# A four-batch transformer block on one core: extra buffers for the first batch's numerators and expert weights, both heads' late scores in one step, and a new static order

## The edit

- The first batch has six numerator places instead of four, and the product with the values runs two pairs of units behind instead of one. The two extra places lie in buffers of B that are not in use yet.
- The first batch has seven places for expert weights instead of four, the extra ones also in B's arena.
- B's two score steps of a tile become one: it takes two banks, writes the mask into both, and issues the products of the two heads by turns. The second step keeps its place in the order for the other engines, but holds no TensorE work.
- RUNS is another order.

```diff
@@ -299,38 +299,37 @@
 RUNS = """
-F156 M2 F1 M1 F1 M2 F1 M4 F2 M1 F2 M1 F2 M1 F4 M5 F1 M1 F2 M1 F1 M2 F2 M3
-F4 M4 F5 M2 F8 M3 F4 M2 F1 M2 F3 M5 F1 M2 F1 M1 F1 M1 F1 M1 F6 M3 F5 M2
...
+F156 M2 F1 M2 F1 M1 F2 M2 F3 M8 F2 M1 F5 M1 F7 M7 F2 M3 F2 M1 F4 M2 F7 M4
+F1 M1 F2 M2 F1 M7 F14 M1 F2 M4 F2 M1 F1 M3 F6 M1 F2 M1 F2 M1 F7 M1 F2 M1
...
+B1 M2 B1 M1 B212
 """
@@ -360,6 +359,8 @@
         return ["D"] if n in ("toT", "h", "GT", "b2", "lqk", "lkv", "lv", "ls", "lo", "loT", "lwo", "sT", "lM", "rk", "eo") else []
+    if n == "s":
+        return ["B", "B"] if rest[2] == 0 else []
     return ["B"] if n not in ("in", "fin") else []
@@ -382,7 +383,7 @@
         summed = summed or (who, b, *label) == ("F", B - 1, "pv_last", 1)
-        for kind in kinds(who, label):
+        for turn, kind in enumerate(kinds(who, label)):
             left[kind] -= 1
@@ -391,8 +392,11 @@
                 back = {"s": 2, "p": 2, "o": 3, "t": 1}
+                rest = label[1:]
                 if n in back:
                     rest = (rest[0], rest[1] - back[n], *rest[2:])
+                if n == "s":
+                    rest = (*rest[:2], turn)
                 t.add(slots, b, "f" + n, *rest)
@@ -549,9 +553,11 @@
         fqT = carve(ba, [128, 4, 128])
+        fkT_at = ba[1]
         fkT = carve(ba, [128, 4, 2, 2, 64])
         U = carve(ba, [128, 3, 512])
-        GL = [carve(ba, [128, 512]) for i in range(2)]
+        GL_both = carve(ba, [128, 1024])
+        GL = [GL_both[:, 512 * i:512 * i + 512] for i in range(2)]
 
@@ -631,6 +637,21 @@
             raw[n] = carve(ba, shape)
+
+        more_w = [carve(ba, [128, ROW]) for _ in range(3)]
+        assert ba[1] * 4 <= fkT_at * 4
+        more_p = [U[:, 0:2, :].rearrange("p a b -> p (a b)"), GL_both]
+
+        def weight_places(b):
+            return W12 + (more_w if b == 0 else [])
+
+        def weights_in(b, j):
+
+            n = len(weight_places(b))
+            return j % n, sum(len(range(j % n, SLOTS, len(weight_places(q)))) for q in range(b) if j % n < len(weight_places(q))) + j // n + 1
+
+        def numerator_places(b):
+            return P + (more_p if b == 0 else [])
 
@@ -711,10 +732,11 @@
 
-                def load_experts(i):
-                    for j in range(2 * i, min(2 * i + 2, SLOTS)):
+                def load_experts(b, js):
+                    for j in js:
                         e = sp.value_load(expert[0:1, j:j + 1], min_val=0, max_val=E - 1)
-                        sp.dma_start(W12[j % WRING], A["W12"][bass.ds(e, 1)].rearrange("o p n -> (o p) n")).then_inc(sg(f"w_in{j % WRING}"), 16)
+                        k = weights_in(b, j)[0]
+                        sp.dma_start(weight_places(b)[k], A["W12"][bass.ds(e, 1)].rearrange("o p n -> (o p) n")).then_inc(sg(f"w_in{k}"), 16)
 
@@ -738,17 +760,17 @@
                         sp.wait_ge(sg("experts"), b + 1)
-                        for i in range(WRING // 2):
-                            load_experts(i)
+                        ahead = len(weight_places(b))
+                        load_experts(b, range(ahead))
                         yield middle_at(b, "sT", 0)
...
                             yield middle_at(b, "eo", i)
-                            if i + WRING // 2 < PAIRS:
+                            if 2 * i + ahead < SLOTS:
                                 read(sp, b, "eo", i)
-                                load_experts(i + WRING // 2)
+                                load_experts(b, range(2 * i + ahead, min(2 * i + ahead + 2, SLOTS)))
                             if i % 2:
@@ -833,6 +855,7 @@
                     o = slot(b, "O", half, g)
+                    places = numerator_places(b)
                     if kc >= 4 * half:
@@ -840,7 +863,7 @@
                         for jp in range(2):
-                            pb = P[(2 * pair + jp) % PRING].rearrange("p (j n) -> p j n", j=2)
+                            pb = places[(2 * pair + jp) % len(places)].rearrange("p (j n) -> p j n", j=2)
                             ct = 2 * r + jp
@@ -875,7 +898,7 @@
 
-                    lag = None
+                    lag, behind = [], 2 if b == 0 else 1
                     for n_, (g, kc, jp) in enumerate(attention_units(half)):
@@ -894,11 +917,12 @@
                         if jp == 1:
-                            if lag is not None:
-                                values(b, half, *lag)
-                            lag = (g, kc, pair)
+                            if len(lag) == behind:
+                                values(b, half, *lag.pop(0))
+                            lag.append((g, kc, pair))
                     yield front_at(b, "pv_last", half)
-                    values(b, half, *lag)
+                    for late in lag:
+                        values(b, half, *late)
 
@@ -1063,10 +1087,10 @@
                         for j in range(2 * i, min(2 * i + 2, SLOTS)):
-                            loads = (SLOTS - j % WRING + WRING - 1) // WRING
-                            pe.wait_ge(sg(f"w_in{j % WRING}"), 16 * (loads * b + j // WRING + 1))
+                            k, loads = weights_in(b, j)
+                            pe.wait_ge(sg(f"w_in{k}"), 16 * loads)
                             for c in range(HC):
-                                ins = pe.matmul(p[:, j % 2, c, :], W12[j % WRING][:, 128 * c:128 * c + 128],
+                                ins = pe.matmul(p[:, j % 2, c, :], weight_places(b)[k][:, 128 * c:128 * c + 128],
                                                 xsT[j // 8 % 2][:, 128 * (j % 8):128 * (j % 8) + 128], start=True, stop=True)
@@ -1078,7 +1102,7 @@
                                 ins = pe.matmul(p[:, 128 * (j % 2):128 * (j % 2) + 128], hbuf[i % 2][:, j % 2, c, :],
-                                                W12[j % WRING][:, HF + 128 * c:HF + 128 * c + 128], start=(c == 0), stop=(c == HC - 1))
+                                                weight_places(b)[weights_in(b, j)[0]][:, HF + 128 * c:HF + 128 * c + 128], start=(c == 0), stop=(c == HC - 1))
                         ins.then_inc(filled(b, "eo", i), 1)
@@ -1237,26 +1261,30 @@
 
-                def score_step(b, l, t, r):
-                    p = fill(pe, b, "fs", l, t, r)
-                    pe.matmul(p.rearrange("p (a b) -> p a b", b=128), win[:, min(t, 1), :],
-                              identb[:, :].unsqueeze(1).to_broadcast([128, 4, 128]),
-                              start=True, stop=False, skip_group_check=True)
+                def score_step(b, l, t):
+
+                    ps = [fill(pe, b, "fs", l, t, r) for r in range(2)]
+                    for p in ps:
+                        pe.matmul(p.rearrange("p (a b) -> p a b", b=128), win[:, min(t, 1), :],
+                                  identb[:, :].unsqueeze(1).to_broadcast([128, 4, 128]),
+                                  start=True, stop=False, skip_group_check=True)
                     is_free(pe, b, "ft", l, t, 1)
...
                     s = t % 2
-                    rr = slice(64 * r, 64 * r + 64)
                     for c in range(4):
...
                             ww = slice(64 * w, 64 * w + 64)
-                            if w:
-                                keys = kb[rr, s:s + 3:2, :]
-                            else:
-                                keys = kb[rr, 1:3, :] if s else kb[rr, 0:4:3, :]
-                            ins = pe.matmul(p[ww, 128 * c:128 * c + 128].rearrange("p (a b) -> p a b", a=2), fqT[rr, c, ww], keys,
-                                            start=False, stop=True, skip_group_check=True)
-                    ins.then_inc(filled(b, "fs", l, t, r), 1)
+                            for r, p in enumerate(ps):
+                                rr = slice(64 * r, 64 * r + 64)
+                                if w:
+                                    keys = kb[rr, s:s + 3:2, :]
+                                else:
+                                    keys = kb[rr, 1:3, :] if s else kb[rr, 0:4:3, :]
+                                ins = pe.matmul(p[ww, 128 * c:128 * c + 128].rearrange("p (a b) -> p a b", a=2), fqT[rr, c, ww], keys,
+                                                start=False, stop=True, skip_group_check=True)
+                                if c == 3 and w == 1:
+                                    ins.then_inc(filled(b, "fs", l, t, r), 1)
 
@@ -1297,9 +1325,9 @@
                         for r in range(2):
-                            if scores:
-                                yield back_at(b, "s", l, i, r)
-                                score_step(b, l, i - 2, r)
+                            if scores and r == 0:
+                                yield back_at(b, "s", l, i, 0)
+                                score_step(b, l, i - 2)
                             if fresh:
@@ -1373,10 +1401,11 @@
                         p = read(act, b, "S", half, g, kc, jp).rearrange("p (j n) -> p j n", j=2)
-                        if k >= PRING:
-
```

(45 more changed lines are left out.)

## The computation

```python
x = L0_attn_hidden                                   # (4, 1024, 128) float32
x = layernorm(x + L0_attn(x))                        # stream F: global causal attention, then local windows of 32
x = layernorm(x + L0_ffn(x))                         # stream M: 2 of 8 experts for each token
x = layernorm(x + L1_attn(x))                        # stream M: linear attention
x = layernorm(x + L1_ffn(x))                         # stream B: two layers of the block below
...
# L0_attn, global part: 16 heads of 8, 4 key heads
probs = softmax(where(causal, q @ k.T / sqrt(8), -1e30)); o = probs @ v
...
# L0_ffn
h = gelu(einsum('bsf,efh->bseh', x, W1) + b1)        # E = 8, hidden 512
expert_out = einsum('bseh,ehf->bsef', h, W2) + b2
out = einsum('bsef,bse->bsf', expert_out, selected)  # two gates of a token are not zero
...
# L1_ffn, two layers; 8 heads of 64, windows of 64 that look one window back
q, k = rotary_xpos(l2norm(q) * qs, l2norm(k) * ks)
sim = einsum('bhwid,bhwjd->bhwij', 8 * q, k)
attn = softmax(where(mask, -max, sim)); o = attn @ v
x = x + o @ wo
x = x + (a * gelu(g)) @ w2 + b2                      # a, g = layernorm(shift(x)) @ w1 + b1
```

## Baseline

| | us |
|---|---|
| time before, median of 3 | 2121.96 (2120.88 to 2123.11) |
| profiled execution, its own time | 2120.55 |
| its span in the profile | 2118.8 |
| TensorE (PE) busy | 1676.3 (79%) |
| ScalarE (ACT) busy | 1227.0 (58%) |
| VectorE (DVE) busy | 1106.9 (52%) |
| GpSimd (POOL) busy | 782.4 (37%) |

### Profiler output for the unedited kernel

The page is one execution under the profiler, slowest core; times in us unless marked ns, Lnnn a source line. Parts: engine busy times, 40 slices in busy tenths (PEclk is TensorE's granted clock), DMA queues, the critical chain, the costliest instruction groups (busy, mean ns, idle before and its releaser), DMA issues.

```text
span 2118.8 us, 37408 instructions
## 1 busy us (share of the span) xinstructions
PE 1676.3 (79%) x13911; PEld 1084.7 (51%) x13911; DVE 1106.9 (52%) x2039; ACT 1227.0 (58%) x2809; POOL 782.4 (37%) x654
## 2 busy tenths in 40 slices
PE   3866377697896889889787887889797885788786
PEld 2214354333564666553464666544574674556563
DVE  4114600146874644665868444664866343565573
ACT  3663256354663788648564786469554663256572
POOL 2430412334533345336425245255406233153450
PEclk7787677777897999889998998899999998789997
DMA  4000123201111333001002342010003341010110
GB/s 148 1 1 1 58 88 110 68 5 58 36 27 60 100 112 97 22 19 35 21 9 88 107 120 74 1 28 23 17 7 102 114 134 39 5 43 24 29 25 10
DMA packets 64213, 109.52 MB, mean 52 GB/s; under 512 B 12463, under 2 KB 37283, under 8 KB 63907
## 3 DMA queue, kind: packets, MB, share of 16 engines
q1 hardware_dynamic: 58339, 98.23, 15.8%
q0 software_dynamic: 4096, 8.40, 1.3%
q10 hardware_dynamic: 1600, 0.52, 0.1%
HBM read 74.40 MB, written 15.93 MB: 43 GB/s over the span
## 4 chain that ended last, share of the span: by engine, by line
PE 47%; DVE 18%; ACT 14%; issue 9%; POOL 5%; DMA 4%; another core or an unknown queue 1%; SPq 1%; ACTq 0%; DVEq 0%; POOLq 0%
PE PX L845 5%; PE PX L1069 4%; PE PX L1237 4%; PE PX L1170 3%; PE PX L1257 3%; ACT back_arena L1545 3%; ACT front_arena L1380 3%; PE PX L1080 3%; PE PX L1191 3%; PE PX L893 2%; POOL front_arena L2249 2%; ACT middle_arena L1493 2%; DMA middle_arena<-in_W 2%; PE PX L1293 2%; PE PX L1181 1%
## 5 line engine op out<-in xcount | busy, mean ns | idle before, releaser
L1380 ACT ACTIVATE front_arena<-PX 128x1024 f32<-128x1024 f32 (+3 forms) x384 | 294.2, 821 | 120.5 <-PE PX L893 103.5
L2249 POOL TENSOR_TENSOR front_arena<-front_arena,tri 128x256 f32<-128x256 f32 x256 | 197.2, 786 | 408.3 <-ACT front_arena L1380 407.7
L2312 POOL TENSOR_TENSOR back_arena<-back_arena 128x512 f32<-128x512 f32 x128 | 189.7, 1486 | 375.3 <-DVE back_arena L2108 375.0
L1237 PE MATMUL PX<-wqkv,hT 128*128 128x512 f32 x384 | 220.2, 667 | 27.0 <-ACT back_arena L1545 16.7
L845 PE MATMUL PX<-front_arena 128*32 128x512 f32 (+3 forms) x1536 | 193.0, 579 | 55.1 <-POOL front_arena L2249 37.7
L1545 ACT ACTIVATE back_arena<-PX,fnm 128x128 f32<-128x128 f32 x512 | 181.7, 374 | 85.4 <-DVE fnm L2115 83.0
L2317 POOL TENSOR_TENSOR fy<-fm,minus_half 128x16 f32<-128x16 f32 x64 | 191.9, 2998 | 58.4 <-DVE fm L2131 56.6
L2115 DVE TENSOR_REDUCE fnm<-PX 128x4 f32<-128x512 f32 x128 | 88.3, 690 | 152.9 <-PE PX L1257 136.2
L893 PE MATMUL PX<-front_arena 32*128 32x512 f16 (+3 forms) x768 | 122.5, 366 | 25.9 <-ACT middle_arena L1493 10.6
L1257 PE MATMUL PX<-back_arena 64*64 64x128 f32 x2048 | 142.7, 279 | 0.2 <-ACT back_arena L1583 0.2
L1939 DVE COPY middle_arena<-PX 128x256 f32<-128x256 f32 (+1 forms) x48 | 19.8, 413 | 233.5 <-PE PX L1080 233.5
(11 more groups left out here) (294 smaller groups left out, 3493.9 us busy)
## 6 DMA issues: line engine op xcount, KB each, us to landing
W<-in_W SPq DMA_DIRECT2D x48, 514.0 KB
middle_arena<-in_W SPq DMA_DIRECT2D x44, 514.0 KB
back_arena<-back_arena SPq DMA_DIRECT2D x128, 128.0 KB, 2.4
xpos<-x_tables SPq DMA_DIRECT2D x64, 128.0 KB, 2.1
y_rows<-middle_arena SPq DMA_DIRECT2D x20, 256.0 KB, 5.5
middle_arena<-x_rows SPq DMA_DIRECT2D x8, 512.0 KB, 4.3
x_tables<-back_arena SPq DMA_DIRECT2D x1, 2048.0 KB, 8.3
out_y<-Nb SPq DMA_DIRECT2D x64, 32.0 KB, 1.6
```

The lines of the kernel that those rows point to most:

```text
L1237: pe.matmul(p, hT[:, 128 * i:128 * i + 128], wqkv[:, l, c:c + 512], start=True, stop=True).then_inc(filled(b, "f" + n, l, i), 1)
L1380: act.activation(pb[:, :, 0:n], p[:, :, 0:n], ACT.Exp, scale=INV_SQRT_HD).then_inc(freed(b, "S", half, g, kc, jp), 1)
L2249: pool.tensor_tensor(pb, pb, tri[:, :].unsqueeze(1).to_broadcast([128, 2, 128]), ALU.mult).then_inc(sg("masked"), 1)
L2312: pool.tensor_tensor(T1[k % 2][:, hs, :], T1[k % 2][:, hs, :], T2[:, hs, :], ALU.add).then_inc(sg("rot"), 1)
```

## On the chip

Faster: a run takes 2.7% less time than it did.

The changed kernel takes 2066.39 us (median of 9 runs, 2057.97 to 2076.74) against 2123.34 us (10 runs). The ratio is 0.9729, 95% interval 0.9706 to 0.9753: faster by about 57 us. The profiled execution was one of the longer ones, with a span of 2076.1 us, 42.7 us under that of before. So the two profiles show 43 of the 57 us; where the other 14 lie they cannot say.

The account below looks back on a forecast made before the run. The prediction took TensorE, busy 169.40 of 200 us, to bound the stretch where late scores mix with other streams. It summed 25 (mixed scores) + 4 (last stretch) + 13 (numerators) + 10 (weights) = 52 us, so 2070 us, range 2038 to 2103.

Parts of the forecast that it names:

- The weights' term: First batch: seven expert places hide part of 13.7 us of weight waits and similar ones beside them; 10 us counted.
- The numerators' term: First batch: six numerator places and values two pairs behind loosen ScalarE's 30.1 us wait for score products; 13 us counted.
- the overlap: B's score step: products of two heads, in different halves of the array's rows, overlap in one span of about 1.1 us.
- the price on TensorE: B's score step: both heads take about 1.65 us instead of 2.66, 64 us less over 64 tiles.
- the share that reaches the end: Mixed stretches, about 48 tiles: half of the TensorE time saved on scores is on the path, 25 us.
- its strongest way to lose: Float32 products do not overlap, first head's scores come 1 us later, key projection waits for their bank: about 2140 us.
- it can give back several us: The new order: it can give back several us anywhere; no term in the sum.
- The last stretch: B's scores at the end: VectorE waits for GpSimd's roots before the second head's maximum, so 4 of 16 us counted.

## Looking back

### Why the prediction of the time was right and most of its terms were wrong

**The main cause is the three extra places for expert weights in the first batch.** The forecast was 2070 us and the kernel takes 2066. But the forecast put 29 of its 52 us on the joint score step, 13 on the numerators and 10 on the weights. With the weight places taken back alone the changed kernel took 2127.36 us, 1.0042 of the kernel before: without them the rest of the change is worth nothing in sum. With the weight and numerator places alone the kernel took 2073.38 us, 0.979 of before.

**The weights' term was too small.** Weight and numerator places alone, in the old order, brought 43 us. About 14 of them are there at the first expert product (261 instead of 274 us), where the numerators have done their part, which leaves about 29 where 10 were forecast; the stretch from the first expert product to the last shrank from 125 to 94 us. Taking the weight places out of the changed kernel cost about 66 us (0.9729 to 1.0042 of before). The forecast counted 10 us out of the waits for weights that it saw, 13.7 us for one group of buffers and 7.2 beside it for the others. In that stretch TensorE's idle time fell by 18.7 us, so nearly all of these waits went, and its busy time fell by another 12.3 us, which the sum did not have. That is the clock: with the waits the granted clock of the stretch was 0.77, so the work between them was slow too. The Trainium skill, in "TensorE: Matmul & The Clock Gate", Part 1, says that the throttled state is the default and activity releases it. The trace agrees: with TensorE idle for 38.1, 19.4 and 9.6 us of the stretch (before, places alone, all of the change) the granted clock was 0.77, 0.84 and 0.92. What is won there reaches the end: with the places alone B's first score step came at 487 us instead of 528, and those 41 us were still there at the end. The new order, which puts fewer of the next batch's steps between the expert products, brings the stretch down to 68 us (with 66 of 555 records moved behind it), but 17 us of that come back in the next stretch, which takes up those steps at a clock of 0.71.

**The numerators' term held.** The last score product of the first batch's global attention started at 129 instead of 143 us, 14 us earlier, where 13 were forecast; in the four other kernels with six places it started at 126 to 128 us, in the two others with four at 144 and 145.

**The score step: the overlap was right, the price on TensorE was right, the share that reaches the end was wrong.** That float32 products of the two halves of the rows overlap was inferred from two half-precision products, and it holds: 32 records take 1.10 us, as 16 did in 1.09, and the step 1.55 us where 1.65 was forecast. (The Trainium skill, in "TensorEngine Tiling (Array Packing)", Key Properties, says that different tiles can run in parallel; this agrees.) The step that failed is the next one: half of what TensorE saves in the tiles that run beside the other streams was counted as time won, 25 us, because TensorE was busy 169 of 200 us there. That busy share was taken for a bound by TensorE's amount of work. It is not one. In the mixed stretch (from B's first score step to M's last product) the joint step saved 51.9 us of TensorE work in the new order and shortened the stretch by 10 us; in the old order it made the stretch 38 to 40 us longer. In the whole kernel the joint step is worth about 14 us in the new order (0.9796 without it, 0.9729 with it).

**What takes it back is the banks.** B has three banks in turn. The joint step takes two at once, and the key projection and then the values stand, in TensorE's fixed order, behind the exponentials that must empty them. With the joint step alone the kernel before took 2159.81 us, 1.5% longer: three waits for a bank held by ScalarE grew from 19.7 to 66.0 us in the mixed stretch. The forecast had named this wait, of the key projection for a bank, in its strongest way to lose (about 2140 us), but only for the case that the products do not overlap; it came although they do. The Trainium skill warns in "TensorEngine Tiling (Array Packing)", PSUM Bottleneck, that the copy out of PSUM may become the limit when tiling speeds up TensorE; here it was that the banks were held, not a busier ScalarE (828.8 us busy against 832.2). No run gave B a fourth bank, so the banks as the cause rest on these waits, which the last column below has for every kernel: 43 to 66 us with the joint step, 17 to 20 without.

**The order was missing from the sum, and it goes with the joint step.** The forecast said of it only that it can give back several us. Alone it took 2159.85 us, 1.0159 of before; with the order of before in its place the changed kernel took 2106.53 us, 0.9912. All kernels by parts, as ratios to the kernel before, beside the length of the mixed stretch and the three waits for banks in it:

| extra places | joint scores | new order | ratio | mixed stretch, us | waits for banks, us |
|---|---|---|---|---|---|
| no | no | no | 1 | 1311 | 19.7 |
| yes | no | no | 0.9790 | 1305 | 18.2 |
| no | yes | no | 1.0148 | 1351 | 66.0 |
| no | no | yes | 1.0159 | 1328 | 17.8 |
| yes | yes | no | 0.9912 | 1343 | 63.7 |
| yes | no | yes | 0.9796 | 1329 | 17.2 |
| numerators only | yes | yes | 1.0042 | 1311 | 45.3 |
| yes | yes | yes | 0.9729 | 1319 | 43.2 |

In the mixed stretch the joint step costs 38 to 40 us in the old order, and saves 10 in the new one (1329 to 1319), where the three waits are some 20 us shorter; the new order costs 17 to 24 us there without the joint step. The lengths are of one execution each. On top of the places joint step and order bring 0.9790 to 0.9729, about 13 us; the two intervals (0.9759 to 0.9820 and 0.9706 to 0.9753) lie close beside each other, so this part is small and not sharply known, and the profiled executions do not show it (spans of 2071.2 and 2076.1 us, the second from an execution 12 us above the median).

**The last stretch gave nothing.** 4 us were counted for B alone at the end; it took 278 us instead of 279, with 17.9 us less TensorE work. VectorE there still waits for GpSimd's root (1.38 us at 1983.90) before the second head's maximum.

So the sum was right by luck: two errors cancelled. The places alone brought 43 us where 13 + 10 = 23 were forecast, 20 too few; the joint step and the order brought about 13 on top of them where 25 + 4 = 29 were forecast, 16 too many.

What stays open: how the gain of the places divides between weights and numerators with the old order was read from the stretches (31 and 14 us), and neither was tried alone; which steps of the new order make the joint step's waits for banks shorter was not isolated.

### What to carry to other kernels

A wait in a stage with one or two streams is worth more than its own row: add the work around it that would run at the higher clock (here 12.3 us of busy time beside 18.7 us of idle time), and price the stage as a whole. A saving on an engine that is busy 169 of 200 us is worth only what the buffers let through: before counting it, follow who frees the banks that the shortened step needs, above all when it takes two where it took one. A new static order and a new step are one change; each alone made this kernel slower, by 1.6% and 1.5%.

### What the runs showed of the hardware

The granted clock of the first batch's experts went with their waits for weights in the same order of steps: 0.72 with 37.4 us of waits (132 us long), 0.92 with none (68 us), and sixteen product records took 3.99 us behind such a wait and 1.95 us without; 29 of the 64 us between the two stretches are busy time. Float32 products of 64 rows for two halves of the array, into two banks, overlapped in full in the score step: 32 records in 1.10 us, where 16 records that used one half had taken 1.09.
